# Third layer of a four-layer graph network: the values leave PSUM by VectorE, behind the keys, in place of ScalarE

**Trace summary.** The page is one execution under the profiler, slowest core; times in us unless marked ns, Lnnn a source line. Parts: engine busy times, 40 slices in busy tenths (PEclk is TensorE's granted clock), DMA queues, the critical chain, the costliest instruction groups (busy, mean ns, idle before and its releaser), DMA issues. The chain is left out here.

```text
span 139.3 us, 3783 instructions; the slowest of 8 cores (136.7 to 139.3 us)
## 1 busy us (share of the span) xinstructions
PE 119.4 (86%) x1226; PEld 103.9 (75%) x1226; DVE 95.5 (69%) x462; ACT 112.2 (81%) x401; POOL 71.8 (52%) x74
## 2 busy tenths in 40 slices
PE   6139977999898999999999997989998989599771
PEld 2039967979796898889887887887987977577550
DVE  0058095419867978788779695986498468975973
ACT  3040789899979999999989988899879979986450
POOL 1039236569869467499556960367416830860000
PEclk9999996899999999999999999999999999969998
DMA  3999991000000000000000000000000000100204
GB/s 70 221 327 270 370 349 42 2 0 0 5 0 0 5 0 2 0 7 0 0 5 5 0 5 0 2 5 0 0 2 5 0 0 7 75 0 2 80 0 151
DMA packets 2724, 7.02 MB, mean 50 GB/s; under 512 B 272, under 2 KB 1040, under 8 KB 2448
## 3 DMA queue, kind: packets, MB, share of 16 engines
q1 hardware_dynamic: 2560, 6.69, 15.0%
q10 hardware_dynamic: 144, 0.08, 0.4%
HBM read 5.72 MB, written 1.05 MB: 49 GB/s over the span
## 5 line engine op out<-in xcount | busy, mean ns | idle before, releaser
L739 ACT ACTIVATE att<-att,negmax 128x128 f32<-128x128 f32 x128 | 49.6, 394 | 2.5 <-DVE negmax L1101 2.5
L1439 POOL TENSOR_TENSOR att<-att,rsum 128x512 f32<-128x512 f32 (+1 forms) x32 | 33.5, 1062 | 15.7 <-DVE rsum L1110 15.6
L739 ACT ACTIVATION_READ_ACCUMULATOR att<-att,negmax 128x1 f32 x128 | 24.7, 193 | 0.0
L370 PE MATMUL bank<-small,att 128*128 128x128 f32 x128 | 17.9, 285 | 1.6 <-ACT x1T L761 0.6
L747 ACT COPY attT<-bank 128x1024 f32<-128x1024 f32 x16 | 16.2, 1011 | 3.6 <-PE bank L370 3.6
L285 PE MATMUL bank<-xT_hi,w_hi 128*128 128x256 f32 x64 | 12.5, 323 | 7.2 <-DVE w_hi L1030 5.4
L1101 DVE CUSTOM_DVE_ANT_0 att<-bank,log_adj 128x128 f32<-128x128 f32 x64 | 14.2, 285 | 5.6 <-PE bank L353 5.6
L370 PEld LDWEIGHTS bank<-small,att 128*128 128x128 f32 x128 | 14.8, 146 | 3.3 <-POOL att L1439 2.3
L285 PEld LDWEIGHTS bank<-xT_hi,w_hi 128*128 128x128 f32 x64 | 9.9, 215 | 9.0 <-DVE w_hi L1030 6.3
L1101 DVE CUSTOM_DVE_ANT_0 att<-bank,edge_b 128x128 f32<-128x128 f32 x64 | 14.2, 284 | 1.4 <-PE bank L353 1.3
L285 PE MATMUL bank<-xT_hi,w_lo 128*128 128x256 f32 x64 | 11.8, 313 | 0.0
(11 more groups left out here) (100 smaller groups left out, 310.1 us busy)
## 6 DMA issues: line engine op xcount, KB each, us to landing
w_raw<-in_weights SPq DMA_DIRECT2D x1, 1280.0 KB, 13.2
w_raw<-in_weights SPq DMA_DIRECT2D x4, 256.0 KB, 7.1
X<-in_x SPq DMA_DIRECT2D x1, 1024.0 KB, 15.3
x0T<-in_x_t SPq DMA_DIRECT2D x1, 768.0 KB, 9.7
out<-x4T SPq DMA_DIRECT2D x3, 256.0 KB, 2.0
ADJ<-in_adj SPq DMA_DIRECT2D x1, 512.0 KB, 8.0
fc_raw<-in_fc_rev SPq DMA_DIRECT2D x1, 512.0 KB, 11.2
x0T<-in_x_t SPq DMA_DIRECT2D x1, 256.0 KB, 6.2
```

The source lines that it names most:

```text
L370: mm = nc.tensor.transpose(at_banks[:, s // HALF, s % HALF * N:(s % HALF + 1) * N], att[:, j, s, :], ident)
L739: ins = nc.scalar.activation(att[:, j, s, :], att[:, j, s, :], ACT.Exp, bias=negmax[:, j, s:s + 1], scale=-1.0, accum_out=asum[:, j, s:s + 1])
L1439: nc.gpsimd.tensor_tensor(att[:, j, part, :], att[:, j, part, :], rsum[:, j, part].unsqueeze(2).broadcast_to([P, part.stop - part.start, N ...
```

**Timings so far.**

- median of 3 runs: 141.29 us (141.06 to 141.41)
- the profiled execution's own time: 141.1 us
- its span, slowest core (the cores: 136.7 to 139.3): 139.3 us
- busy share of TensorE, ScalarE, VectorE, GpSimd: 86%, 81%, 69%, 52%
- ScalarE, copy of V: 8 of them, 573 to 592 ns
- ScalarE, copy of node_b: 4 of them, 153 to 163 ns
- stretch 80 to 90 us: TensorE, VectorE, ScalarE busy: 8.81, 8.09, 8.63 us
- stretch 90 to 100 us: the same: 9.30, 7.03, 10.00 us
- stretch 100 to 113 us: the same: 12.12, 9.69, 11.63 us

**Task.**

```python
Q = (x @ W_q + b_q).reshape(B, N, H, hd)
K = (x @ W_k + b_k).reshape(B, N, H, hd)
V = (x @ W_v + b_v).reshape(B, N, H, hd)
scores = jnp.einsum('bihd,bjhd->bhij', Q, K) / jnp.sqrt(jnp.float32(hd))
a = x @ w_g[:D]
c = x @ w_g[D:]
soul_bias = a[:, :, None] + c[:, None, :] + b_g
scores = scores + (soul_bias + jnp.log(adjacency + EPS))[:, None, :, :]
attn = jax.nn.softmax(scores, axis=-1)
out = jnp.einsum('bhij,bjhd->bihd', attn, V).reshape(B, N, D)
return out + x
```

```python
feat_proj = jnp.einsum('bnd,de->bne', feats, W_fc) + b_fc
q = jnp.einsum('bnd,do->bno', feat_proj, w_q) + b_q
k = jnp.einsum('bnd,do->bno', feat_proj, w_k) + b_k
logits = q + jnp.swapaxes(k, 2, 1)
masked = logits + (1.0 - adj_mat) * NEG_BIG
masked = jnp.where(masked >= 0, masked, LEAKY_SLOPE * masked)
out = jnp.einsum('bnm,bmd->bnd', jax.nn.softmax(masked, axis=-1), feat_proj)
return out + feats
```

**Change tried.** In items 4 to 7 the copies of node_b and V move from ScalarE's list to VectorE's, directly behind `dve_keys` of the same item. The waits and the semaphore that they signal are the same. Items 0 to 3 keep the copies on ScalarE. Three functions without a decorator, which nothing called, are deleted as well; they made no instructions.

```diff
         def act_values(act, n):
             act.wait_ge(v_ready, n + 1)
             wait(act, pv_ready, 2 * (n - 1))
-            if layer_of(n) == 1:
-                wait(act, edge_done, 2 * pair_of(n))
-                nc.scalar.copy(node_b[:, :, :], bank[:, VB:VB + 2, D:DX])
             nc.scalar.copy(V[:, n % 2, :, :], bank[:, v_bank(n):v_bank(n) + 2, 0:D]).then_inc(v_done, 1)
...
             act_att(act, 3, 0)
-            act_values(act, 4)
             act_masked_probs(act, 1, BOTH)
...
             act_att(act, 4, 0)
-            act_values(act, 5)
             act_masked_probs(act, 2, BOTH)
...
             act_att(act, 5, 0)
-            act_values(act, 6)
             act_masked_probs(act, 3, BOTH)
...
             act_att(act, 6, 0)
-            act_values(act, 7)
             act_masked_probs(act, 4, BOTH)
...
+        def dve_values(dve, n):
+            dve.wait_ge(v_ready, n + 1)
+            wait(dve, pv_ready, 2 * (n - 1))
+            wait(dve, edge_done, 2 * pair_of(n))
+            nc.vector.tensor_copy(node_b[:, :, :], bank[:, VB:VB + 2, D:DX])
+            nc.vector.tensor_copy(V[:, n % 2, :, :], bank[:, VB:VB + 2, 0:D]).then_inc(v_done, 1)
...
             dve_keys(dve, 4)
+            dve_values(dve, 4)
             dve_low_out(dve, 3, 0)
...
             dve_keys(dve, 5)
+            dve_values(dve, 5)
             dve_edge_bias(dve, 5)
...
             dve_keys(dve, 6)
+            dve_values(dve, 6)
             dve_edge_bias(dve, 6)
...
             dve_keys(dve, 7)
+            dve_values(dve, 7)
             dve_edge_bias(dve, LAST)
```

More of the change, by code:

```diff
@@ L615, in _ @@
             pe_masked_attend(pe, LAST, (1,))
[L619 to L691, removed]
@@ L941, in _ @@
             act_masked_probs(act, LAST - 1, BOTH)
-            act_masked_exps(act, LAST, (1,))
-            act_masked_probs(act, LAST, (0,))
-            act_masked_probs(act, LAST, (1,))
[L948 to L1021, removed]
@@ L1346, in _ @@
             dve_masked_out(dve, LAST - 1, BOTH)
-            dve_masked_out(dve, LAST, (0,))
-            dve_masked_out(dve, LAST, (1,))
-        def _(dve):
-            nc.vector.memset(warm[:, :], 0.0).then_inc(warm_set, 1)
-            dve_split_w(dve, 0)
-            dve_low_w(dve, 1)
-            dve_low_w(dve, 2)
-            dve_keys(dve, 0)
-            for t in range(0, LAST):
-                m = t - MASKED_AFTER
-                if layer_of(t) == 1:
-                    dve_edge_bias(dve, t)
-                dve_add_edges(dve, t, 0)
-                if exists(t - 1) and layer_of(t - 1) == 0:
-                    dve_low_out(dve, t - 1, 0)
-                if exists(m - 1):
-                    dve_masked_norm(dve, m - 1, BOTH)
-                dve_head_max(dve, t, 0)
-                if exists(m) and layer_of(m) == 0:
-                    dve_scale_x1(dve, m)
-                if exists(m - 1):
-                    dve_masked_out(dve, m - 1, BOTH)
-                if t == 0:
-                    dve_gates(dve, 0)
-                if exists(t - 1) and layer_of(t - 1) == 0:
-                    dve_low_out(dve, t - 1, 1)
-                dve_add_edges(dve, t, 1)
-                dve_reciprocals(dve, t, 0, 0)
-                if t == 1:
-                    dve_gates(dve, 1)
-                    dve_gates_2(dve)
-                dve_head_max(dve, t, 1)
-                dve_reciprocals(dve, t, 0, 1)
-                if exists(t - 1):
-                    if layer_of(t - 1) == 0:
-                        dve_residual(dve, t - 1)
-                    else:
-                        dve_add_out(dve, t - 1, BOTH)
-                dve_keys(dve, t + 1)
-                if t == 0:
-                    dve_row0(dve)
-                dve_reciprocals(dve, t, 1, 0)
-                if exists(m):
-                    dve_masked_logits(dve, m, BOTH)
-                dve_reciprocals(dve, t, 1, 1)
-                if t == 0:
-                    dve_low_w(dve, 3)
-                    dve.wait_ge(log_done, 2)
-                    nc.vector.tensor_scalar(log_adj[:, 1], log_adj[:, 1], row_all[:, R_G:R_ALL], None, ALU.add)\
-                        .then_inc(log_const, 1)
-                if exists(t - 1) and layer_of(t - 1) == 0:
-                    dve_norm(dve, t - 1)
-            dve_edge_bias(dve, LAST)
-            dve_add_edges(dve, LAST, 0)
-            dve_masked_norm(dve, LAST - 3, BOTH)
-            dve_head_max(dve, LAST, 0)
-            dve_masked_out(dve, LAST - 3, BOTH)
-            dve_add_out(dve, LAST - 1, BOTH)
-            dve_add_edges(dve, LAST, 1)
-            dve_reciprocals(dve, LAST, 0, 0)
-            dve_head_max(dve, LAST, 1)
-            dve_reciprocals(dve, LAST, 0, 1)
-            dve_masked_logits(dve, LAST - 2, BOTH)
-            dve_reciprocals(dve, LAST, 1, 0)
-            dve_reciprocals(dve, LAST, 1, 1)
-            dve_last_scale(dve)
-            dve_masked_norm(dve, LAST - 2, BOTH)
-            dve_masked_logits(dve, LAST - 1, BOTH)
-            dve_masked_out(dve, LAST - 2, BOTH)
-            dve_add_out(dve, LAST, (0,))
-            dve_masked_norm(dve, LAST - 1, BOTH)
-            dve_masked_low_x(dve, LAST, (0,))
-            dve_add_out(dve, LAST, (1,))
-            dve_masked_low_x(dve, LAST, (1,))
-            dve_masked_out(dve, LAST - 1, BOTH)
-            dve_masked_logits(dve, LAST, (0,))
-            dve_masked_logits(dve, LAST, (1,))
-            dve_masked_norm(dve, LAST, (0,))
-            dve_masked_norm(dve, LAST, (1,))
```

**Outcome.** The kernel with the change took 144.66 us in the median (144.28 to 145.01), the kernel before 141.18 us on the same chip. That is 3.48 us slower, where 1.8 us were forecast.

The account below looks back on a forecast made before the run. The prediction took the turns between items to bound the kernel, where TensorE waits for keys, queries and values to leave PSUM. Delays of 2.25 us less 0.45 us given back left 1.8 us: 143.1 us, range 141.9 to 144.0 us.

Parts of the forecast that it names:

- took off 0.45 us as given back: Among the exponentials, where ScalarE leads, its saved copies were to return a little of the delay, 0.45 us.
- the last of the three (queries, keys, values): At each item's turn, V's copy behind the keys on VectorE would finish last and hold TensorE's scores.
- The sum of these delays: Scores of items 4 to 7 starting later because of V's copy on VectorE, 2.25 us together.
- Item by item: Delay of the scores: item 4 0.25 us, item 5 0.75, item 6 0.85, item 7 0.4.
- From the end of the keys to the end of V: On VectorE, small node_b and then V in one instruction should take about 0.75 us.
- From the end of V to the scores: In item 6 gate transposes also wait for V and precede the scores; 0.2 us allowed after V.
- The rival that ScalarE paces the items: ScalarE, full from 90 to 100 us, sets the pace; 140.1 us; chance of faster by over 0.3% 0.09.

**Why the prediction was wrong.**

The main cause first. Copying V on VectorE behind the keys, in items 4 to 7 (the four pairs of graphs in layer 3), puts it, and in three items the gate transposes too, into the series in front of the scores, and TensorE waits out nearly all of it: 2.5 us over four items. The rest, 0.94 us, comes from TensorE's clock: the wait in front of item 5's scores is followed, on some cores, by a stretch at half clock, in which TensorE loses about 1.6 us. With that wait filled by matmuls that nothing reads the kernel took 143.72 us instead of 144.66 us, though the scores still started as late. The prediction failed at two steps: it had no term for the clock, and it took off 0.45 us as given back, of which the traces show 0.1.

- The direction held: the prediction said that the copy would become the last of the three (queries, keys, values) in front of the scores and so delay them. TensorE's waits there are ended by VectorE's V (0.67, 0.76 and 0.54 us in items 5, 6 and 7).
- The sum of these delays was forecast as 2.25 us and is 2.50 us on a core at full clock. Item by item: 0.25 forecast and 0.38 found for item 4, 0.75 and 0.63 for item 5, 0.85 and 0.97 for item 6, 0.4 and 0.52 for item 7. Two small misses partly cancel in items 6 and 7. From the end of the keys to the end of V, 0.75 us was forecast, and it was 0.67 us (85.60 less 84.93 in item 5) and 0.66 us (102.32 less 101.66 in item 6). From the end of V to the scores, with the gate transposes between, 0.2 us was allowed, and it was 0.41 us (102.73 less 102.32).
- "Where ScalarE does lead, among the exponentials, a little of the delay is given back", 0.45 us, failed. From the scores of item 4 to the keys' copy of item 5 it is 13.95 us before and 13.85 after, so 0.1 us comes back there (the delays above have it in them). Behind that nothing does: on cores at full clock it is 13.42 us before and after from the scores of item 5 to the next keys' copy, and 11.92 us from those of item 6; from the scores of item 7 to the end of the span the median of the eight cores is 26.1 us before and 26.2 us after. With the clock kept up, the kernel was 2.55 us slower than the kernel before, and the delays add up to 2.48 us. ScalarE's saved 2 us turned up as idle time, 1.3 us more in front of the exponentials, which wait for row maxima of the same delayed scores, and 1.7 us more in front of the copy of attT. Through these stretches ScalarE, though busy for 10.00 us of 10 in one of them, had no backlog to work off.
- The step that is missing altogether is the clock. The delays were added up as if each cost its own length. With item 5 alone moved the kernel took 142.63 us, 1.46 us more, of which its delay explains 0.72, and the clock fell there on 2 of 8 cores. With items 4, 6 and 7 moved and item 5 left, it took 142.96 us, 1.79 us more, no more than their delays, and no clock fell between 80 and 100 us. In the kernel before, TensorE already stood idle for 1.04 us ahead of a short transpose just before these scores, and kept its clock. Another 0.67 us less than a microsecond later lowered it on 3 of 8 cores in the changed kernel, and waits of 0.76 and 0.54 us at items 6 and 7, without such a neighbour, did not.
- The rival that ScalarE paces the items and that the time falls to 140.1 us has no support in any run: all five kernels with a copy of V moved to VectorE took at least 142.63 us.

The Trainium skill, "TensorE: Matmul & The Clock Gate", section "HAM oscillation — how this bites in real kernels", describes matmuls that wait for their data, lose their clock and begin the next tile cold; the waits there are for DMA and last some 3 to 5 us. The trace agrees in what follows the wait, with 1.84 us against 1.17 us for the same 32 matmuls, but here waits of 1.05 and 0.67 us close together were enough.

The Trainium skill, "VectorE: DVE Perf Modes", section on the TRN2 errata, puts a copy of 512 columns from PSUM to SBUF, without a faster mode, at 120 + 512 cycles of 0.96 GHz on VectorE and at 172 + 512 cycles of 1.2 GHz on ScalarE, which makes estimates of 658 and 570 ns. The traces agree in the order and nearly in size, 680 ns against 587 ns. With V copied ahead of the keys in items 6 and 7 the delays there were gone all the same, so this difference is not what costs.

What stays open: why the clock falls on some cores of an execution and not on others with the same idle times. The cores differ in when they arrive there (scores of item 5 from 84.25 to 86.79 us, counted from each core's own start), and in the changed kernel the three lie between 84.80 and 85.74 us and the others outside; but in the kernels with only item 5 moved, or with V first in items 6 and 7, cores that arrive in that same range kept their clock (85.00, 85.08 and 85.47 us), and of two cores that both arrived at 85.47 us with V first in items 6 and 7 one lost it. No run varied the arrival alone.

The clock falls at other places as well, and that limits what the tenths of a microsecond above can carry. Between 120 and 135 us it fell on 1 of 8 cores of the kernel before (core 5, 0.50 at 121.5 to 124 us), on none of the changed kernel, on 5 with item 5 alone moved, on 4 with items 4, 6 and 7 moved, on 3 with the wait filled and on 6 with V first in items 6 and 7. From the scores of item 7 to the end it took 26.4 to 27.5 us on these cores and 25.8 to 26.6 us on the others. So part of the 0.74 us that item 5 alone took beyond its delay can come from there, and the agreement of 1.79 with 1.80 us is partly luck. The 0.94 us that the filled wait gave back can't be explained that way, as the filled kernel had three such falls and the changed kernel none.

**What to carry to other kernels.**

Before moving a copy to a less busy engine, look at which engine's copies already run side by side in front of one wait: two copies of 0.6 and 0.9 us in parallel are worth more than an even load, and if the copy has to move, it should stand where its input is ready and that engine idle (here ahead of the keys, which took the cost of two items to nothing). A saving on an engine counts only if it has a backlog; follow what its next long stretch waits for. And add up TensorE's idle times around a new wait, not the new wait alone: where several lie close together, a lowered clock can more than double the price (0.63 us of delay and 0.94 us for the clock at item 5), and a few matmuls into a free bank tell that cost from the wait's own.

**What the runs showed of the hardware.**

- A wait of 0.67 us, 0.9 us after one of 1.05 us, was enough for the granted clock to fall from full (2.4 GHz) to half (1.2 GHz) there on 8 of 24 cores in the three profiled executions that had it, and on none of 24 in the three that did not (the kernel before, item 5 left to ScalarE, or the wait filled).
- The fall costs more than the wait that brings it: 15.38 us from scores to scores at full clock, 16.99 us with the fall, 1.6 us for a wait of 0.67 us.
- The time is that of the slowest core, so a loss of 1.6 us on some cores cost 0.94 us in the median: the slowest core without it (142.3 us in the profiled execution) is not far below the slowest with it (143.0 us).
- The clock fell in the kernel before as well, at other places: 0.50 at 8 to 14 us on core 4 and at 121.5 to 124 us on core 5.
